# Sort batches of a graph layer's first sweep: dealt five in four units instead of six in five

## What was changed

The number of batches done before unit v, beyond the 7 of part ONE, was (6v + 1) // 5 and is now 5v // 4. Everything that asks `batches_in` follows.

```diff
 def batches_in(u):

     def done(v):
-        return len(SIZES[ONE]) + min((v * 6 + 1) // 5, len(BATCH) - len(SIZES[ONE]))
+        return len(SIZES[ONE]) + min(v * 5 // 4, len(BATCH) - len(SIZES[ONE]))
     return range(done(u), done(u + 1))
```

## The program it belongs to

```python
def _L0_gnn_ref(x, weight, row, col, vals):
    h = jnp.einsum('nf,ef->ne', x, weight)
    msgs = vals[:, None] * h[col]
    out = jax.ops.segment_sum(msgs, row, num_segments=N_NODES)
    return out
...
x = x + _L0_gnn_ref(_layernorm(x, axis=-1), L0_gnn_weight, src, dst, edge_weight)
x = x + _L0_ffn_ref(_layernorm(x, axis=-1)[None], L0_ffn_Wg, L0_ffn_bg, L0_ffn_W1, L0_ffn_b1, L0_ffn_W2, L0_ffn_b2)[0]
```

## Where the time went without the edit

| what | value |
|---|---|
| time, median of 3 runs | 401.23 us (400.97 to 401.38) |
| the profiled execution's own time | 398.68 us |
| its span | 396.9 us |
| granted TensorE clock, mean | 0.978 of full speed |
| busy: TensorE, VectorE, ScalarE, GpSimd | 361.1, 318.7, 261.4, 262.4 us |
| 224 gathers on GpSimd (L461) | 235.2 us busy, 76.9 us idle before them |

### Profiler output for the unedited kernel

How to read it: one execution, slowest core, us unless ns; L and a number is a source line. 1 busy time by engine, 2 the same in 40 slices (tenths; PEclk the granted TensorE clock), 3 DMA queues, 4 the chain that set the end, 5 groups by cost and what they waited for, 6 DMA issues and landing times.

```text
span 396.9 us, 7693 instructions
## 1 busy us (share of the span) xinstructions
PE 361.1 (91%) x2714; PEld 234.1 (59%) x2714; DVE 318.7 (80%) x847; ACT 261.4 (66%) x613; POOL 262.4 (66%) x311
## 2 busy tenths in 40 slices
PE   4969988899999899999946599999999999999975
PEld 4646544465556566666613467756766676777752
DVE  5799763966687779995956789989999999999862
ACT  4787818123111686799686878877888888888640
POOL 4845437777777777774777777777777777774000
PEclk9999989899999999999969989999999999999999
DMA  7901117777777866767966667777777777776001
GB/s 226 348 5 54 53 53 220 230 246 236 247 229 211 235 209 192 210 193 204 312 205 187 173 190 206 208 208 227 222 228 220 226 225 219 222 224 185 29 28 53
DMA packets 32454, 75.42 MB, mean 190 GB/s; under 512 B 10888, under 2 KB 10888, under 8 KB 32416
## 3 DMA queue, kind: packets, MB, share of 16 engines
q0 software_dynamic: 17920, 58.73, 50.3%
q1 hardware_dynamic: 14496, 16.20, 11.9%
HBM read 66.53 MB, written 8.39 MB: 189 GB/s over the span
## 4 chain that ended last, share of the span: by engine, by line
PE 62%; DVE 11%; POOL 10%; ACT 8%; issue 5%; DMA 4%; SPq 0%; ACTq 0%; DVEq 0%
PE bank L1028 27%; PE bank L1142 18%; POOL rows L461 10%; PE bank L1099 8%; DMA rows<-h_dram,at_i 3%; ACT ratio_rows L562 2%; PE bank L1198 2%; DVE sort_tiles L783 2%; PE bank L1062 1%; ACT ratio_rows L551 1%; PE bank L1228 1%; PE bank L1036 1%; PE bank L1212 1%; PE bank L1073 1%; PE bank L1158 1%
## 5 line engine op out<-in xcount | busy, mean ns | idle before, releaser
L461 POOL DMA_INDIRECT rows<-h_dram,at_i x224 | 235.2, 1050 | 76.9 <-issue 66.4
L1142 PE MATMUL bank<-rows,wsel 128*128 128x512 f16 x448 | 121.2, 389 | 7.0 <-DVE rows L847 7.0
L551 ACT ACTIVATE ratio_rows<-rows,ratio 128x512 f16<-128x512 f16 x128 | 81.8, 717 | 8.9 <-DMA rows<-h_dram,at_i 8.9
L1142 PEld LDWEIGHTS bank<-rows,wsel 128*128 128x128 f16 x448 | 59.8, 137 | 44.4 <-issue 12.2
L1028 PE MATMUL bank<-wgT,xnT 128*128 128x512 f16 x192 | 47.0, 397 | 1.3 <-DVE xnT L752 1.3
L847 DVE TENSOR_TENSOR rows<-rows,ratio_rows 128x2048 f16<-128x2048 f16 x32 | 39.0, 1219 | 9.5 <-ACT ratio_rows L551 9.3
L1099 PE MATMUL bank<-sort_tiles 128*128 128x192 f16 (+1 forms) x256 | 44.9, 341 | 1.1 <-DVE sort_tiles L783 1.1
L1028 PE MATMUL bank<-xnT,w1s 128*128 128x128 f16 x768 | 45.4, 219 | 0.0
L1028 PE MATMUL bank<-w2s,sharedT 128*128 128x512 f16 x192 | 44.1, 379 | 1.1 <-DVE result L944 0.9
L1028 PEld LDWEIGHTS bank<-xnT,w1s 128*128 128x128 f16 x768 | 43.0, 98 | 0.0
L1099 PEld LDWEIGHTS bank<-sort_tiles 128*128 128x128 f16 x256 | 29.1, 116 | 13.6 <-DVE sort_tiles L783 1.9
(11 more groups left out here) (170 smaller groups left out, 538.2 us busy)
## 6 DMA issues: line engine op xcount, KB each, us to landing
out_dram<-result SPq DMA_DIRECT2D x16, 256.0 KB
rows<-h_dram,at_i POOLq DMA_INDIRECT x224, 4.0
acc<-in_x_dram SPq DMA_DIRECT2D x3, 1024.0 KB, 10.5
h_dram<-result SPq DMA_DIRECT2D x8, 256.0 KB, 4.1
h_dram<-sharedT SPq DMA_DIRECT2D x7, 256.0 KB, 3.9
acc<-in_x_dram SPq DMA_DIRECT2D x2, 512.0 KB, 4.5
wg_in<-in_L_gnn_weight_dram SPq DMA_DIRECT2D x1, 1024.0 KB, 8.8
sort_tiles<-in_L_ffn_W_dram SPq DMA_DIRECT2D x4, 256.0 KB, 5.8
```

The lines of the kernel that those rows point to most:

```text
L461: g.indirect_dma_start(row_tile(n, t), None, h_dram[0:EARLY * P if c == ONE else N, :], bass.IndirectOffsetOnAxis(ap=at_i[c][:, b, t:t + 1 ...
L551: last = nc.scalar.activation(ratio_rows[:, k % 2, t, :], row_tile(n, sub * TI + t)[:, 0:D], ACT.Copy, scale=ratio[c][:, b, sub * TI + t:s ...
L1142: last = nc.tensor.matmul(out_ap, left, right, start=(first and t == 0 and i == 0), stop=(t == m - 1 and i == len(terms) - 1))
```

## Timing with the edit

Faster: a run takes 0.7% less time than it did.

The changed kernel takes 398.78 us (median of 20 runs, 396.06 to 401.43) against 401.09 us (median of 20, 398.56 to 404.29) for the kernel before. The ratio is 0.993 with a 95% interval of 0.9906 to 0.9953, which on 401.09 us is 2.8 us less (1.9 to 3.8); the two medians alone lie 2.3 us apart. The profiled execution took 397.48 us, with a span of 395.7 us and a mean granted clock of 0.978, as before. The runs of one kernel lie 5 to 6 us apart, more than the change moves them, so a place in two single traces is compared here only with what came before it in the same trace.

The account below looks back on a forecast made before the run. The prediction took GpSimd's gather issue to bound the first sweep, its losses reaching the end. Its terms, -3.45 + 0.75 + 0.3, were put at about -2.7 us, giving 398.5 us, range 397.3 to 400.6.

Parts of the forecast that it names:

- In the first sweep GpSimd sets the pace: First sweep: GpSimd issues gathers back to back, 0.30 us before each, with one long stop from 89.6 us on.
- It saves 3.75 - 0.30 = 3.45 us at GpSimd: Second sweep's first gather: GpSimd's 3.75 us wait for ScalarE's copy of the third part's places shrinks to 0.30 us.
- -3.45 + 0.75 + 0.3: Whole time: copy wait saved, less ScalarE's late scaling and unit 12's held gathers; given as -2.4 to -3, about -2.7 us.
- The last batch is summed by about 179 and the copy runs near 181, before GpSimd asks: TensorE and ScalarE, unit 11: places summed by about 179, copy near 181, before GpSimd asks at 184.1.
- GpSimd passes what it loses to the end: From 209.99 to 254.8 the chain is only gathers, then TensorE from 269.8; GpSimd's loss at 184 reaches the end.
- GpSimd at 209.99 asks for unit 16's buffer without slack, and will wait the 0.75 us by which ScalarE comes late: Second sweep: ScalarE's first scaling comes about 2.7 us earlier rather than 3.45; GpSimd waits the difference at unit 16's buffer.
- Unit 8's messages end 2 us later and may hold unit 12's gathers by 0.3 us: First sweep: unit 8's messages end some 2 us after 151.07; unit 12's gathers, from about 152.9, may wait 0.3 us.
- The strongest way to a slower time: Doubled batches in units 7 and 11 hold TensorE and buffers over 3.45 us, about 402.5 us; slower given 0.08.

## Looking back

### Why the prediction was right, and where its steps were not

The main cause: the copy of the third part's places reached ScalarE too late, and GpSimd, which paces the kernel from there to 254 us, stood 3.75 us idle for it between the two sweeps. The change brings the copy ahead of three hot steps, and the idle time falls to the ordinary 0.30 us. With nothing but the copy moved ahead of one hot step and one eviction, the kernel before fell from 401.3 to 398.36 us; with the whole change but the copy behind the three hot steps and the eviction it took 402.3 us, and GpSimd waited 3.26 us again.

- "In the first sweep GpSimd sets the pace" did not hold before the change. GpSimd issued without a stop there, but it was ahead: what set the start of the second sweep was the copy at the end of the other engines' work. The copy began 103.95 us after the eighteen message products of unit 0 on TensorE (83.37), and 103.92 us after them with only unit 8's second batch moved, though GpSimd came 1.3 us later there. It is after the change that GpSimd sets the pace, and from its first gather at 58.30 to 254 us it never waits longer than 0.31 us.
- "It saves 3.75 - 0.30 = 3.45 us at GpSimd" was right in kind and in size. Between GpSimd's 96th and 97th gather the two traces swing by 3.45 us against each other. The time fell by 2.8 us (1.9 to 3.8), and by 3.5 us (2.3 to 4.7) with the last batch alone moved, around the forecast 2.7 (398.5 us forecast, 398.78 measured). Both intervals hold 3.45 as well as 2.7, so it is not resolved that anything ate into the saving. The prediction's own terms, -3.45 + 0.75 + 0.3, add up to -2.4 and not to -2.7, and the 0.75 was nothing (below): that the sum came so near the median is in part luck.
- "The last batch is summed by about 179 and the copy runs near 181, before GpSimd asks" held: TensorE ended the batch at 179.8 and the copy ran at 181.14.
- "GpSimd passes what it loses to the end" held: its 1.4 us lead at the 97th gather was 1.5 us at the start of the last gather of its chain (252.03 against 253.50), and 1.2 us at the end; between them, at the 113th gather, it was 0.5 us, since single gathers differ in length. The Trainium skill, "Perfetto Trace Analysis", section "DMA Instruction — SWDGE (GPSIMD)", says of a DMA that GpSimd issues, as it does these gathers, that the recorded end is the end of the writing of its descriptors and not of the movement of its data. The trace agrees: the gather issued at 191.92 before is 0.95 us long, and its rows landed 7.96 us after its start. It is the issuing, 0.94 us and 0.30 us each at the least, that paces the kernel here.
- "GpSimd at 209.99 asks for unit 16's buffer without slack, and will wait the 0.75 us by which ScalarE comes late" was wrong. The row names TensorE as releaser of a 0.30 us gap, but 0.30 us stand before every gather. That gather is the 113th, the first of the second sweep's third unit, and by the code it needs only the messages of unit 14, which TensorE had ended at 193.1. TensorE's end at that moment was a coincidence; after the change GpSimd never waits there, though ScalarE's first scaling came 2.9 us sooner and not 3.45. Unit 16's buffer is needed by the 121st gather, at 222.16, some twelve microseconds later. This term was zero.
- "Unit 8's messages end 2 us later and may hold unit 12's gathers by 0.3 us" was right in mechanism and too small. The messages ended 2.1 us later (154.16 against 151.24 in the chain, less the 0.86 us by which TensorE was late from the start). With only that batch moved, GpSimd waited 1.00 us there, and 1.42 us with the batches moved and the copy late: 0.7 and 1.1 us over the ordinary gap. It also waited 0.57 and 0.89 us at unit 11's gathers, which the prediction did not name. In both kernels the copy still came last, so these waits cost nothing at the 97th gather. In the changed kernel's own trace they are absent: GpSimd's first gather was 1.9 us later than before, and it came to unit 12's at 154.59, just after the messages had ended (154.16).
- What stands in place of the false term is a thing that the prediction left out: the size of the gain changes from one execution to the next. The late copy was a gate. The execution of the kernel before waited 3.75 us at it, one with only unit 8's second batch moved, in which GpSimd came later, waited 2.39 us, and one with only the copy moved, in which GpSimd took 129.5 us for its first 96 gathers instead of 126.7, would by its trace not have waited at all. The change can save only the wait that the execution would have had. An estimate for the two kernels in which the last batch is early: had the copy come 103.95 us after the message products of unit 0, it would have cost the changed kernel's trace 2.2 us (GpSimd was ready 101.94 us after them) and that with the last batch alone moved 3.5 us (100.70). So in these traces the gain lies between none and 3.5 us, and the measured 2.8 us is in between. How the executions are spread between these ends is not shown: each kernel has one trace. The times do not show it either. A gate that takes up GpSimd's losses should bring them closer together, but their standard deviation is 1.4 us before and 1.6 us after the change (20 runs each).

The strongest way to a slower time, doubled batches that hold TensorE and the buffers, did not come true. With the unit 8 batch alone moved the kernel took 401.53 us against 401.3 us (ratio 1.0014, 0.9989 to 1.004): in its trace about 1 us of new waits stood ahead of a wait for the copy that was 1.4 us shorter.

### What to carry to other kernels

Where an engine issues back to back and has one long gap, look at what stands in program order ahead of the instruction that ends the gap, on the other engine: here a tiny copy (0.27 us) stood behind a hot step and an eviction that nobody needed sooner, and moving the copy alone was worth as much as dealing the work anew. A gap at such a gate also hides losses ahead of it, so once the gate is gone, earlier waits begin to count. And a releaser beside a gap that every instruction of the line has is no wait: count which buffer the instruction needs before you take a term from it.

### What the runs showed that was not expected

GpSimd's pace is not the same in every execution of nearly the same program. From its first gather to its 96th it took 126.7 us before, 126.9 after, 126.3 with the last batch alone moved, and 129.5 with the copy alone moved, though in none of these four did it wait for anything longer than the ordinary gap on the way. The last one's extra time lies in the gathers themselves: one took 3.35 us and one 1.86, where none took more than 1.62 in the other three. Its first gather started anywhere from 56.0 to 60.0 us. Both spreads are as large as the effect of the change.

The first rows of the second sweep land slowly while the expert weights are loaded. The gather at 191.92 in the chain before took 7.96 us to land, where the median of all gathers was 4.0:

```profile
191.92 7.96 DMA rows<-h_dram,at_i
199.98 2.56 ACT ratio_rows L551 x4
```

After the change ScalarE waited 0.23 us for these rows instead of 4.24. That was worth nothing by itself: with the loads early and the copy late the time was 402.3 us.
